# Transposed input one graph further ahead, and the guard of the softmax sums rebuilt without two-input VectorE instructions

## The diff under test

The layernorm, transposition and rounding of the input run one step earlier for each graph: graph h+5 is transposed in step h, and VectorE takes `xt_lo` of graph h+4 there. The waits that keep the buffers apart and the loads of x are shifted with it. For the guard, GpSimd writes the folded sums of each row beside the row's greatest score into one tile `part`; VectorE takes the largest of these 17 numbers (`greatest_part`) at the end of step h, which is zero only where all scores of the row are; GpSimd makes `pad` and `guarded` of it in the next step (`guard_sums`), behind `rest_of_o` and ahead of `root2`; VectorE takes the reciprocal and spreads it over the 32 columns of each head by a reduction over an axis of length one. `zero_max` is dropped.

```diff
         row_sum = [sb(f"row_sum{g}", [P, HEADS], F32, s1) for g in range(2)]
-        zero_max = [sb(f"zero_max{g}", [P, HEADS], F32, s1) for g in range(2)]
+        part = sb("part", [P, HEADS, FOLDED + 1], F32, s1)
         folded = sb("folded", [P, HEADS], F32, s1)
...
         s_mm, max_done, exp_done = sem("s_mm"), sem("max_done"), sem("exp_done")
-        fold_done, zero_done, folded_done = sem("fold_done"), sem("zero_done"), sem("folded_done")
+        fold_done, extreme_done, folded_done = sem("fold_done"), sem("extreme_done"), sem("folded_done")
         pad_done, guard_done, inv12_done, inv_done = sem("pad_done"), sem("guard_done"), sem("inv12_done"), sem("inv_done")
...
-        STEPS = range(-5, B + 4)
+        STEPS = range(-6, B + 4)
         def has(n):
...
                 t = h // 2
-                if h % 2 == 0 and 2 <= t + 3 < PAIRS:
-                    reached(sp, xn_done, 2 * (t + 1) + 2)
-                    load_x(t + 3)
+                if h % 2 == 1 and 2 <= t + 4 < PAIRS:
+                    reached(sp, xn_done, 2 * (t + 2) + 2)
+                    load_x(t + 4)
                 if h == B - 1:
...
                 reached(pe, ot_lo_done, n + 1)
-                reached(pe, xt_lo_done, min(n + 6, B))
+                reached(pe, xt_lo_done, min(n + 7, B))
                 g = n % 2
...
                 reached(pe, xt_lo_done, n)
-                reached(pe, x1_done, n - 5)
+                reached(pe, x1_done, n - 6)
                 for c in range(DC):
...
                     attend(h - 1)
-                if has(h + 4):
-                    transpose_x(h + 4)
+                if has(h + 5):
+                    transpose_x(h + 5)
             pe.wait_ge(pooled_done, B)
...
                     round_o(h - 2)
-                if has(h + 3):
-                    round_x(h + 3)
+                if has(h + 4):
+                    round_x(h + 4)
                 if has(h):
...
                     take_inverse(h - 1)
-                if has(h + 4):
-                    normalise_x(h + 4)
+                if has(h + 5):
+                    normalise_x(h + 5)
                 if has(h):
...
             def fold_scores(n):
+
+
                 g = n % 2
                 reached(pool, max_done, QUAD * (n + 1))
-                reached(pool, pad_done, n - 1)
-                nc.gpsimd.tensor_scalar(zero_max[g][:], neg_max[g][:], 0.0, HUGE, ALU.is_equal, ALU.mult).then_inc(zero_done, 1)
                 reached(pool, folded_done, n)
+                nc.gpsimd.tensor_scalar(part[:, :, FOLDED], neg_max[g][:], -1.0, None, ALU.mult).then_inc(extreme_done, 1)
                 width = N // 2
...
                     width //= 2
-                    nc.gpsimd.tensor_tensor(fold[:, :, 0:width], fold[:, :, 0:width], fold[:, :, width:2 * width], ALU.add).then_inc(fold_done, 1)
+                    to = part if level == FOLDS - 1 else fold
+                    nc.gpsimd.tensor_tensor(to[:, :, 0:width], fold[:, :, 0:width], fold[:, :, width:2 * width], ALU.add).then_inc(fold_done, 1)
+
+            def guard_sums(n):
+
+                reached(pool, folded_done, n + 1)
+                nc.gpsimd.tensor_scalar(pad[:], folded[:], 0.0, HUGE, ALU.is_equal, ALU.mult).then_inc(pad_done, 1)
+                reached(pool, exp_done, HEADS * (n + 1))
+                reached(pool, inv12_done, n)
+                pool.wait_ge(pad_done, n + 1)
+                nc.gpsimd.tensor_tensor(guarded[:], pad[:], row_sum[n % 2][:], ALU.add).then_inc(guard_done, 1)
             def add_output_bias(n):
...
                     rest_of_o(h - 2)
+                if has(h - 1):
+                    guard_sums(h - 1)
                 if has(h - 3):
...
                     add_output_bias(h - 1)
-                if has(h + 5):
-                    root1(h + 5)
+                if has(h + 6):
+                    root1(h + 6)
             for m in GPSIMD_SPLITS:
...
                         reached(dve, fold_done, FOLDS * (n - 1))
-                        reached(dve, zero_done, n - 1)
+                        reached(dve, extreme_done, n - 1)
                         reached(dve, s_mm, n + 1)
...
                                         xt_hi[p][:, :, cols].bitcast(F32), ALU.subtract).then_inc(xt_lo_done, 1)
+            def greatest_part(n):
+                reached(dve, fold_done, FOLDS * (n + 1))
+                reached(dve, extreme_done, n + 1)
+                reached(dve, pad_done, n)
+                nc.vector.tensor_reduce(folded[:], part[:], AX.X, ALU.max).then_inc(folded_done, 1)
+
             def invert_sums(n):
                 g = n % 2
-                reached(dve, fold_done, FOLDS * (n + 1))
-                nc.vector.tensor_reduce(folded[:], fold[:, :, 0:FOLDED], AX.X, ALU.add).then_inc(folded_done, 1)
-                dve.wait_ge(folded_done, n + 1)
-                nc.vector.scalar_tensor_tensor(out=pad[:], in0=folded[:], scalar=0.0, in1=zero_max[g][:],
-                                               op0=ALU.is_equal, op1=ALU.mult).then_inc(pad_done, 1)
-                dve.wait_ge(pad_done, n + 1)
-                reached(dve, exp_done, HEADS * (n + 1))
-                nc.vector.scalar_tensor_tensor(out=guarded[:], in0=pad[:], scalar=1.0, in1=row_sum[g][:],
-                                               op0=ALU.mult, op1=ALU.add).then_inc(guard_done, 1)
-                dve.wait_ge(guard_done, n + 1)
+                reached(dve, guard_done, n + 1)
                 nc.vector.reciprocal(inverse_sum[:], guarded[:]).then_inc(inv12_done, 1)
                 dve.wait_ge(inv12_done, n + 1)
-                nc.vector.scalar_tensor_tensor(out=inv_sum[g][:], in0=one_col[:].rearrange("p (h o) -> p h o", h=1).to_broadcast([P, HEADS, HEAD]),
-                                               scalar=1.0, in1=inverse_sum[:].rearrange("p (h o) -> p h o", o=1).to_broadcast([P, HEADS, HEAD]),
-                                               op0=ALU.mult, op1=ALU.mult).then_inc(inv_done, 1)
+                nc.vector.tensor_reduce(inv_sum[g][:], inverse_sum[:].rearrange("p (h o i) -> p h o i", o=1, i=1).to_broadcast([P, HEADS, HEAD, 1]),
+                                        AX.X, ALU.max).then_inc(inv_done, 1)
             def residual(n):
...
             for h in STEPS:
-                if h == -3:
+                if h == -4:
                     for n in range(4 * DC):
...
                     add_bias_and_max(h, (0, 1))
-                if has(h + 3):
-                    rest_of_x(h + 3)
+                if has(h + 4):
+                    rest_of_x(h + 4)
                 if has(h):
...
                     rest_of_u(h - 3)
-                if has(h + 5):
-                    input_stats(h + 5)
+                if has(h + 6):
+                    input_stats(h + 6)
                 if has(h - 3):
...
                     take_v(h + 2)
+                if has(h):
+                    greatest_part(h)
             def choice(b, k):
```

## The program it belongs to

```python
q = (x @ Wq.T).reshape(B, N, NUM_HEADS, HEAD)
k = (x @ Wk.T).reshape(B, N, NUM_HEADS, HEAD)
v = (x @ Wv.T + bv).reshape(B, N, NUM_HEADS, HEAD)
a = jnp.einsum('bnhd,bmhd->bhnm', q, k) * SCALE + encoding_bias[:, None, :, :]
pad_mask = jnp.all(a == 0, axis=-1)
a = jnp.where(pad_mask[..., None], -jnp.inf, a)
a = jax.nn.softmax(a, axis=-1)
a = jnp.nan_to_num(a)
o = jnp.einsum('bhnm,bmhd->bnhd', a, v).reshape(B, N, HIDDEN)
return o @ Wo.T + bo
```

## Where the time went without the edit

| | |
|---|---|
| median of 3 runs | 1798.55 us (1793.66 to 1799.15) |
| profiled execution | 1797.93 us, span 1796.1 us |
| PE busy | 1631.8 us (91%) |
| DVE busy | 1346.3 us (75%) |
| ACT busy | 959.1 us (53%) |
| POOL busy | 809.5 us (45%) |

### Its profile

One profiled execution on the slowest core, in us unless ns is written; L12 is line 12 of the kernel. 1 busy time (PEld: TensorE's weight loads), 2 busy tenths in 40 slices (PEclk: granted clock), 3 DMA queues, 4 the chain that ended last, 5 costly groups with the idle time before them and its releaser, 6 DMA issues.

```text
span 1796.1 us, 44824 instructions
## 1 busy us (share of the span) xinstructions
PE 1631.8 (91%) x12732; PEld 1554.1 (87%) x12733; DVE 1346.3 (75%) x3741; ACT 959.1 (53%) x2780; POOL 809.5 (45%) x1111
## 2 busy tenths in 40 slices
PE   6889888898888988895399999999999999999997
PEld 6778888788888878784399999999999999999997
DVE  3898889988898898986856666666667676666774
ACT  4787777877777777875334222233333433343332
POOL 2666666666666666664422322333233232223333
PEclk8999999999999999997699999999999999999999
DMA  6132323323232232326212222222222222222221
GB/s 226 51 104 96 103 96 108 104 92 104 95 113 96 100 104 95 104 83 230 96 45 67 75 79 66 66 72 69 78 66 66 66 74 79 66 66 66 74 67 41
DMA packets 81260, 159.32 MB, mean 89 GB/s; under 512 B 8672, under 2 KB 46560, under 8 KB 80992
## 3 DMA queue, kind: packets, MB, share of 16 engines
q1 hardware_dynamic: 81120, 157.58, 26.5%
HBM read 94.64 MB, written 62.91 MB: 88 GB/s over the span
## 4 chain that ended last, share of the span: by engine, by line
PE 69%; DVE 22%; issue 4%; ACT 2%; POOL 1%; SPq 1%; DVEq 1%; DMA 0%; POOLq 0%; ACTq 0%
PE bank L368 55%; DVE att L858 7%; PE bank L526 4%; PE bank L396 3%; DVE guarded L879 3%; PE bank L437 2%; PE bank L460 2%; DVE xt_lo L866 2%; PE bank L477 1%; DVE pt L902 1%; PE bank L446 1%; DVE st L895 1%; DVE xu L892 1%; DVE pooled L918 1%; DVE st L913 1%
## 5 line engine op out<-in xcount | busy, mean ns | idle before, releaser
L368 PE MATMUL bank<-w_hi,ut_in 128*128 x1536 | 423.6, 343 | 32.4 <-issue 27.9
L599 ACT ACTIVATE prob<-att,neg_max 128x128 f32<-128x128 f32 x768 | 297.3, 391 | 38.1 <-DVE neg_max L858 38.1
L368 PEld LDWEIGHTS bank<-w_hi,ut_in 128*128 128x128 f32 x1536 | 281.1, 189 | 37.1 <-issue 37.1
L976 DVE SCALAR_TENSOR_TENSOR at_lo<-bank,gate_col,at_hi 128x384 fp32r<-128x384 f32 x256 | 146.0, 612 | 184.7 <-ACT at_hi L688 184.7
L368 PE MATMUL bank<-w_hi,at_hi 128*128 x768 | 257.9, 336 | 5.6 <-DVE at_lo L976 5.6
L368 PE MATMUL bank<-w_lo,ut_in 128*128 x768 | 258.0, 336 | 0.0
L368 PE MATMUL bank<-w_hi,at_lo 128*128 x768 | 257.0, 335 | 0.0
L368 PE MATMUL bank<-w_lo,at_hi 128*128 x768 | 256.6, 334 | 0.0
L688 ACT ACTIVATE at_hi<-bank,gate_col 128x384 fp32r<-128x384 f32 x256 | 134.8, 578 | 203.0 <-PE bank L526 201.1
L368 PE MATMUL bank<-xt_hi,wt_hi 128*128 128x256 f32 x576 | 179.5, 312 | 66.3 <-DVE xt_lo L866 66.3
L712 ACT ACTIVATE hid<-hid 128x384 f32<-128x384 f32 x192 | 95.1, 527 | 269.3 <-DVE hid L988 269.3
(11 more groups left out here) (135 smaller groups left out, 3937.1 us busy)
## 6 DMA issues: line engine op xcount, KB each, us to landing
xu_scratch<-xu SPq DMA_DIRECT2D x64, 384.0 KB, 2.3
ut_scratch<-ut_out SPq DMA_DIRECT2D x64, 384.0 KB, 2.7
ut_in<-ut_scratch SPq DMA_DIRECT2D x64, 384.0 KB, 3.0
xz<-xu_scratch SPq DMA_DIRECT2D x64, 384.0 KB, 3.2
x_in<-in_x SPq DMA_DIRECT2D x32, 384.0 KB, 3.6
xu<-in_x SPq DMA_DIRECT2D x32, 384.0 KB, 3.7
out_dram<-xz SPq DMA_DIRECT2D x64, 192.0 KB, 1.9
w_lo<-in_L_ffn_w SPq DMA_DIRECT2D x8, 1152.0 KB, 9.3
```

What stands on the lines that cost most here:

```text
L368: last = nc.tensor.matmul(acc, lhs[c][a], rhs[c][b], start=start and n == 0, stop=stop and n == len(terms) - 1)
L599: nc.scalar.activation(prob[g][:, hh, :], att[g][:, head, :], ACT.Exp, bias=neg_max[g][:, head:head + 1], scale=-1.0, accum_out=row_sum[g] ...
L976: nc.vector.scalar_tensor_tensor(out=flat(at_lo[:, s * DC:(s + 1) * DC, :]), in0=at_ps[s][:, 0:HALF], scalar=gate_col[:, col, 1:2], in1=fl ...
```

## Expected

TensorE alone was to bound both attention steps, near 10.87 us plus small gaps, say 11.15 us. The saving of 61 x (12.34 - 11.15) = 73 us, experts untouched, gave 1727 us, in 1709 to 1754 us.

## Timing with the edit

Change in run time: -6.4%.

The changed kernel takes 1680.68 us (median of 4 runs, 1679.88 to 1681.8; the profiled execution 1679.88 us), the kernel before in the same comparison 1796.11 us: a ratio of 0.9359, 95% interval 0.9336 to 0.9383.

What follows compares the result with a forecast made beforehand.

Steps and rivals of the forecast that it cites:

- The feared way to a slower kernel: Attention: GpSimd's two instructions ahead of `root2` cost 1 us each, ScalarE grows to 12.5 us a step: 1808 us; slower 0.04.
- The saving forecast: Attention, about 61 steps: mean step falls from 12.34 to 11.15 us, saving 73 us.

Runs made afterwards that it cites:

- look-ahead alone: Kernel before, with the transposed input one graph further ahead and the guard untouched: 1734.3 us, ratio 0.9658.

## Looking back

### Why the forecast of 1727 us was too high

The main cause of the measured gain: in the attention two limits, each above TensorE's own 10.70 us of work a step, took turns, and the change took away both. Even steps lost TensorE's wait of 2.1 us for the transposed input (12.85 to 10.70 us, so 2.15 us), odd steps the excess of VectorE's chain (11.52 to 10.70 us). Over the 29 even and 28 odd steps of the steady part this is 29 x 2.15 = 62 us and 28 x 0.82 = 23 us. Twelve of the even steps had also lost 1.2 to 1.7 us each to stretches of half TensorE clock, 18 us together, and the first two and last four steps and the rest of the program gave some 15 us: 118 us in all. Each part alone gives much less: with the look-ahead alone the kernel took 1734.3 us, with the new guard alone 1759.93 us, so 60 and 34 us of the 115 us that both bring. The other 20 us come only when both are done: the look-ahead alone leaves both steps at the 11.51 us of VectorE's chain, and the new guard alone leaves the even step at 12.86 us with its wait.

- **That the look-ahead removes TensorE's wait for the transposed input: right.** The wait was 25.2 us over 24 graphs before and nothing after; with the look-ahead taken back it was there again (25.1 us over 12 pairs), at a VectorE that was busy for only 145 of 200 us.
- **That VectorE would stop setting the odd step: right.** Its busy time fell from 11.4 and 10.8 us to 8.62 us, about the 8.7 us forecast, and it waited for TensorE in each step (27.9 us over 28 steps at the residual's sum alone).
- **That TensorE alone would bound both steps: right. That it would need 11.15 us a step: wrong, and the largest miss.** It needs 10.70 us. The forecast took 10.84 and 10.89 us from the busy columns of two steps that still had waits in them, and put 0.28 us of gaps on top. The likely reason for the first excess is how a busy column counts: the products of the projection start 0.12 us apart and are shown as 0.28 us long, so ahead of every wait the tail of the last one counts as busy, which in an unbroken stream lies under the next. Gaps there are none in the full pipeline: TensorE is busy for 10.70 of 10.70 us. The measure is the distance between the starts of the same product one step apart, not the busy column. Over 61 steps the 0.45 us are 27 us.
- **That the mean step before was 12.34 us: too low.** It was taken over all 63 steps, and the first two (9.70 and 11.24 us) and the last four (11.30, 12.39, 10.41 and 10.80 us), where the pipeline fills and runs empty, are shorter. In the middle the mean was 12.50 us. That is 61 x 0.16 = 10 us.
- **That the steps after hold no stretch of half clock: right, but by luck.** The forecast took the mean before with these stretches in it and put none in the step after, without a reason. They are 18 us of the gain.
- **That the start costs a microsecond more and the end doesn't move: wrong, the remaining 8 us.** The scores of graph 0 start at 35.1 us as before (35.2 us). The first two steps became 3.5 and 1.1 us shorter; the first of them had the wait for the transposed input and a half-clock stretch too. The last four became 6.2 us shorter together, and what follows them 3.5 us. That is 14 us, of which the sum over 61 steps, four more than the 57 steady ones, already holds 7 us; the rest and the rounding are the 8 us.
- **That moving `guarded` off VectorE frees 1.7 us of its work: right in the sum, wrong in the reason.** The instruction (the guard's sum on 12 numbers) takes 0.17 us by itself. The rest was a hold by GpSimd's fold, which ran 1.83 us beside it. Put back on VectorE in the changed kernel it took 0.17 us and the time stayed at 1681.49 us, because it then started ahead of the fold. And with the whole old guard left on VectorE, but GpSimd's folds made to wait until the inverse is spread, the kernel took 1679.63 us. What counted was that VectorE's two-input instructions and GpSimd's folds no longer meet in series, not which engine has them.
- **The feared way to a slower kernel**, GpSimd's two new instructions at 1 us each holding up ScalarE, did not come: they took 0.27 and 0.21 us.

The saving forecast, 73 us, thus lacked 27 us of the step's floor, 10 us of the mean before and 8 us at both ends, which with the 73 us makes the 118 us seen.

### What to carry to other kernels

When a change removes the last wait of the busiest engine, forecast its step as the pure issue time of its own work, by the spacing of its starts in a stretch without waits; a margin for gaps was wrong here. And look for limits that alternate between even and odd steps, since removing one alone shows only part of the gain. A VectorE instruction on a few numbers that takes over a microsecond may be held and not expensive, though the profile counts it as busy: lay it beside GpSimd's timeline before rewriting it, as one wait that moves GpSimd's work behind it may do the same.

### What the chip showed that I had not expected

- Held instructions. With two inputs in SBUF, an instruction on 12 numbers took 0.17 us beside an idle GpSimd and 1.71 us beside its fold of 1.83 us. The spreading of the inverse over 384 numbers took 0.56 us free, 1.17 us behind the second fold (1.01 us), 2.17 us behind the first. Instructions with one input, such as the spreading as a reduction (0.55 us in every step, also in the last, which has no fold beside it), or with one of their inputs in PSUM, such as the residual's sum (0.55 us), kept their time beside the same folds. The hold works both ways: GpSimd's fold to 128x192 took 0.79 us where VectorE's two-input spreading ran into it (look-ahead alone) and 0.60 us with the spreading as a reduction.
- The clock. TensorE fell to its lower level of 1.2 GHz in twelve of the 29 steady even steps of the kernel before, each of which holds a wait of 2.1 us; the clock fell during the wait or within 1.6 us behind it, and a step with such a stretch shows a mean granted clock of 0.88. What picks the twelve was not tested. With the look-ahead alone, where TensorE's waits are about 0.5 us in each step, the granted clock was 1.00 throughout the steady part; with the guard alone, which keeps the 2.1 us waits, it was 0.98, with nine such steps. The wait's removal thus gave back more than its own length: 18 us of the 118 us.
